# Two PSUM banks for the keys of a graph network's search, written one half ahead, and two banks instead of three for its early dense units

## What was changed

Keys of a pair's first half go to bank 6, of its second half to bank 3 (before, both to bank 3). TensorE starts with the keys of pair 0's first half, and wherever it wrote the keys of a half it now writes those of the half after it; it waits for the matches of the half before the last one, where it had waited for the last. ScalarE writes `side` one pair ahead. The early units use banks 4 and 5 only: turn and turn back share 4, the hidden layer writes 5 and 4, the output layer 5; the turn now waits for the end of the unit before (`ares_ok`), and the hidden layer no longer does.

```diff
--- before.py
+++ after.py
@@ -746,15 +746,16 @@
                     act.wait_ge(az2_ps, d)
                 for q in range(2):
                     act.wait_ge(ac1_ps, 2 * d + q + 1)
-                    act.activation(c1at[:, q, :], psum[5 + q][0:HC, 0:UE], ACT.Gelu, bias=bc1[:, 0:1])\
+                    act.activation(c1at[:, q, :], psum[5 - q][0:HC, 0:UE], ACT.Gelu, bias=bc1[:, 0:1])\
                         .then_inc(ac1_ok, 1)
 
             def gelu_out_early(d):
                 act.wait_ge(az2_ps, d + 1)
                 if d >= 1:
                     act.wait_ge(aback_ps, d)
-                act.activation(g2at[:, :], psum[4][:, 0:UE], ACT.Gelu, bias=bc2[:, 0:1]).then_inc(ag2_ok, 1)
-
+                act.activation(g2at[:, :], psum[5][:, 0:UE], ACT.Gelu, bias=bc2[:, 0:1]).then_inc(ag2_ok, 1)
+
+            sides(0)
             for k in range(STEPS):
                 js, qs = ATTEND_AT.get(k, ()), SEARCH_AT.get(k, ())
                 if 1 <= k <= EARLY:
@@ -763,8 +764,8 @@
                     square_early(k)
                 if k < PAIRS:
                     square_edges(k)
-                if qs:
-                    sides(qs[0])
+                if qs and qs[0] + 1 < PAIRS:
+                    sides(qs[0] + 1)
                 if js and js[0] >= 1:
                     square_last(js[0] - 1)
                 if k < EARLY:
@@ -776,7 +777,8 @@
                 if k in chunk_at:
                     exps(chunk_at[k])
                 for q in qs[1:]:
-                    sides(q)
+                    if q + 1 < PAIRS:
+                        sides(q + 1)
                 if k < EARLY:
                     turned_early(k)
                     gelu_hidden_early(k)
@@ -1071,7 +1073,7 @@
                 dve.wait_ge(key_ps, half + 1)
                 if half >= 1:
                     dve.wait_ge(found_ok, half)
-                ps = psum[3][0:P, 0:TE * P1].rearrange("p (j d) -> p j d", d=P1)
+                ps = psum[6 - 3 * s][0:P, 0:TE * P1].rearrange("p (j d) -> p j d", d=P1)
                 for j in range(TE):
                     t = TP * q + TE * s + j
                     dve.scalar_tensor_tensor(out=match[:, j, :], in0=ps[:, j, 0:P], scalar=src_key[:, t:t + 1],
@@ -1141,7 +1143,7 @@
                     dve.wait_ge(avar_ok, d + 2)
                 elif d >= 1:
                     dve.wait_ge(d_ares, 32 * d)
-                dve.tensor_tensor(resa[:, :, :].rearrange("p j d -> p (j d)"), psum[5][0:P, :],
+                dve.tensor_tensor(resa[:, :, :].rearrange("p j d -> p (j d)"), psum[4][0:P, :],
                                   s1a[:, :, :].rearrange("p j d -> p (j d)"), ALU.add).then_inc(ares_ok, 1)
 
             mark = [0]
@@ -1535,14 +1537,14 @@
             def keys(q, s, chunks_before):
                 half = 2 * q + s
                 pe.wait_ge(side_ok, 2 * (q + 1))
-                if half >= 1:
-                    pe.wait_ge(match_ok, TE * half)
-                    pe.wait_ge(counts_ok, half)
-                if chunks_before:
+                if half >= 2:
+                    pe.wait_ge(match_ok, TE * (half - 1))
+                    pe.wait_ge(counts_ok, half - 1)
+                if s == 1 and chunks_before:
                     pe.wait_ge(weight_ok, chunks_before)
                 for i in range(TE):
                     e = slice((s * TE + i) * P, (s * TE + i + 1) * P)
-                    to = psum[3][0:P, i * P1:(i + 1) * P1]
+                    to = psum[6 - 3 * s][0:P, i * P1:(i + 1) * P1]
                     pe.matmul(to, side[0:RR, 0, e], key_diff[0:RR, 0, :], start=True, stop=False)
                     last = pe.matmul(to, side[0:RR + 1, 1, e], key_diff[0:RR + 1, 1, :], start=False, stop=True)
                 last.then_inc(key_ps, 1)
@@ -1588,6 +1590,7 @@
                 pe.wait_ge(ah1_ok, d + 1)
                 if d >= 1:
                     pe.wait_ge(ag2_ok, d)
+                    pe.wait_ge(ares_ok, d)
                 for i in range(TE):
                     last = pe.transpose(psum[4][:, i * P:(i + 1) * P],
                                         h1a[:, 2 * i:2 * i + 2, :].rearrange("p j d -> p (j d)"), ident[0:P, 0:P])
@@ -1595,26 +1598,30 @@
 
             def hidden_early(d):
                 pe.wait_ge(aturn_ok, d + 1)
-                if d >= 1:
-                    pe.wait_ge(ares_ok, d)
-                    pe.wait_ge(ac1_ok, 2 * d)
                 for q in range(2):
-                    pe.matmul(psum[5 + q][0:HC, 0:UE], wc1_bh[D:2 * D, :] if q else wc1_h[:, :],
+                    pe.matmul(psum[5 - q][0:HC, 0:UE], wc1_bh[D:2 * D, :] if q else wc1_h[:, :],
                               h1at[q * D:(q + 1) * D, :], start=True, stop=True).then_inc(ac1_ps, 1)
 
             def out_early(d):
                 pe.wait_ge(ac1_ok, 2 * d + 2)
                 for q in range(2):
-                    last = pe.matmul(psum[4][q * D:(q + 1) * D, 0:UE], wc2[:, :], c1at[:, q, :],
+                    last = pe.matmul(psum[5][q * D:(q + 1) * D, 0:UE], wc2[:, :], c1at[:, q, :],
                                      start=True, stop=True)
                 last.then_inc(az2_ps, 1)
 
             def back_early(d):
                 pe.wait_ge(ag2_ok, d + 1)
                 for i in range(TE):
-                    last = pe.transpose(psum[5][0:P, i * 2 * D:(i + 1) * 2 * D], g2at[:, i * P:(i + 1) * P], ident[:, :])
+                    last = pe.transpose(psum[4][0:P, i * 2 * D:(i + 1) * 2 * D], g2at[:, i * P:(i + 1) * P], ident[:, :])
                 last.then_inc(aback_ps, 1)
 
+            def keys_after(q, s, chunks_before):
+                if s == 0:
+                    keys(q, 1, chunks_before)
+                elif q + 1 < PAIRS:
+                    keys(q + 1, 0, chunks_before)
+
+            keys(0, 0, 0)
             for k in range(STEPS):
                 js, qs = ATTEND_AT.get(k, ()), SEARCH_AT.get(k, ())
                 c = chunk_at.get(k)
@@ -1622,7 +1629,7 @@
                 if c is not None:
                     logits_by_row(c, sum(len(SEARCH_AT[e]) for e in SEARCH_AT if e < k))
                 if qs:
-                    keys(qs[0], 0, chunks_before)
+                    keys_after(qs[0], 0, chunks_before)
                 if js:
                     turn_weighted(js[0], 0)
                 if c is not None:
@@ -1630,7 +1637,7 @@
                 if 1 <= k <= EARLY:
                     back_early(k - 1)
                 if qs[1:]:
-                    keys(qs[0], 1, chunks_before)
+                    keys_after(qs[0], 1, chunks_before)
                 if js:
                     turn_weighted(js[0], 1)
                 if c is not None:
@@ -1638,9 +1645,9 @@
                 if js:
                     project(js[0], 0)
                 if qs[1:]:
-                    keys(qs[1], 0, chunks_before)
+                    keys_after(qs[1], 0, chunks_before)
                 elif qs:
-                    keys(qs[0], 1, chunks_before)
+                    keys_after(qs[0], 1, chunks_before)
                 if k < EARLY:
                     turn_early(k)
                 if js:
@@ -1648,7 +1655,7 @@
                 if k < EARLY:
                     hidden_early(k)
                 if qs[1:]:
-                    keys(qs[1], 1, chunks_before)
+                    keys_after(qs[1], 1, chunks_before)
                 if js and js[0] >= 1:
                     turn_last(js[0] - 1)
                 if c is not None:
```

## What the kernel has to compute

```python
h = maximum(layernorm(x), 0)
x = x + attention_layer(h, src, dst)          # softmax over the edges of each dst, then tanh
h = maximum(layernorm(x), 0)
# second layer, for every edge (i = src, j = dst)
m = gelu(gelu([h[i], h[j], edge_attr] @ W_m1 + b_m1) @ W_m2 + b_m2)
boxes = segment_sum(m, j)                     # per node
x = x + gelu(gelu([h, boxes] @ W_c1 + b_c1) @ W_c2 + b_c2)
```

## Where the time went without the edit

| | us |
|---|---|
| median of 3 runs (1670.65 to 1675.0) | 1671.67 |
| the profiled execution, its own time | 1669.08 |
| its span in the trace | 1667.3 |
| busy: TensorE / VectorE / ScalarE / GpSimd | 1007.8 / 1177.6 / 797.2 / 1061.4 |

### Its profile

One profiled execution on the slowest core, in us unless ns is written; L12 is line 12 of the kernel. 1 busy time (PEld: TensorE's weight loads), 2 busy tenths in 40 slices (PEclk: granted clock), 3 DMA queues, 4 the chain that ended last, 5 costly groups with the idle time before them and its releaser, 6 DMA issues.

```text
span 1667.3 us, 14781 instructions
## 1 busy us (share of the span) xinstructions
PE 1007.8 (60%) x3848; PEld 574.9 (34%) x3848; DVE 1177.6 (71%) x1855; ACT 797.2 (48%) x1143; POOL 1061.4 (64%) x808
## 2 busy tenths in 40 slices
PE   1444545555555455444417888888888688888810
PEld 1433425344443454433413333333333222222200
DVE  4555568787789568799859999999999555555400
ACT  1223242423334222333326766666666588888700
POOL 7788788867676555700048787878780047777777
PEclk9755566555555655555557888878788789999955
DMA  3222323333333322232255666666575323333211
GB/s 77 59 69 61 73 56 83 86 77 73 81 76 73 72 60 61 63 68 56 51 114 123 158 149 163 157 161 153 142 173 141 98 66 81 81 81 80 67 18 18
DMA packets 141151, 150.07 MB, mean 90 GB/s; under 512 B 104595, under 2 KB 106727, under 8 KB 141070
## 3 DMA queue, kind: packets, MB, share of 16 engines
q1 hardware_dynamic: 102670, 123.36, 29.7%
q0 software_dynamic: 38400, 25.78, 8.7%
HBM read 90.93 MB, written 58.00 MB: 89 GB/s over the span
## 4 chain that ended last, share of the span: by engine, by line
PE 32%; DVE 30%; issue 17%; ACT 11%; POOL 7%; DMA 2%; SPq 1%; DVEq 0%; ACTq 0%
POOL out_dram L662 6%; PE psum_all L1676 4%; PE psum_all L1546 4%; PE psum_all L1706 4%; PE psum_all L1547 3%; ACT side L692 3%; DVE acc L1211 3%; PE psum_all L1741 3%; DVE match L1077 3%; ACT c1t L818 2%; PE psum_all L1695 2%; PE psum_all L1761 2%; DVE e_prod L1031 2%; DVE n_sum L1355 2%; DVE x1n L1352 2%
## 5 line engine op out<-in xcount | busy, mean ns | idle before, releaser
L651 POOL DMA_INDIRECT keep<-table,table_i x200 | 313.8, 1569 | 243.4 <-issue 243.4
L662 POOL DMA_INDIRECT out_dram<-keep,last_idx x200 | 240.4, 1202 | 163.5 <-DVE keep L1477 91.7
L637 POOL DMA_INDIRECT keep<-in_x_dram,src_i x200 | 246.6, 1233 | 134.7 <-DVE psum_all L1008 74.4
L640 POOL DMA_INDIRECT keep<-in_x_dram,dst_i x200 | 259.4, 1297 | 61.0 <-issue 61.0
L1546 PE MATMUL psum_all<-key_diff,side 100*125 100x126 f32 x400 | 126.3, 417 | 196.4 <-ACT side L692 190.9
L1077 DVE SCALAR_TENSOR_TENSOR match<-psum_all,src_key,count_row 125x125 f32<-125x125 f32 x200 | 55.3, 339 | 175.6 <-PE psum_all L1547 175.6
L1546 PEld LDWEIGHTS psum_all<-key_diff,side 100*125 100x125 f32 x400 | 100.7, 310 | 227.7 <-ACT side L692 195.1
L1676 PE MATMUL psum_all<-c1t,wc 96*64 96x500 f32 x336 | 139.2, 795 | 1.6 <-ACT c1t L818 1.6
L1706 PE MATMUL psum_all<-h1t,wc_bh 64*96 64x500 f32 x168 | 96.3, 654 | 49.1 <-ACT c1t L818 49.1
L818 ACT ACTIVATE c1t<-psum_all,bc 96x500 f32<-96x500 f32 x168 | 105.7, 667 | 40.8 <-PE psum_all L1706 39.0
L1522 PE MATMUL psum_all<-ident,wh 125*65 125x125 f32 x200 | 51.8, 411 | 118.5 <-DVE acc L1211 83.6
(11 more groups left out here) (199 smaller groups left out, 2523.3 us busy)
## 6 DMA issues: line engine op xcount, KB each, us to landing
xn<-in_x_dram SPq DMA_DIRECT2D x42, 480.0 KB
out_dram<-resn SPq DMA_DIRECT2D x42, 480.0 KB
src_b<-src_dram SPq DMA_DIRECT2D x25, 390.6 KB
decay<-decay_dram SPq DMA_DIRECT2D x25, 253.9 KB
last_dram<-last_t SPq DMA_DIRECT2D x50, 125.0 KB, 3.1
last_b<-last_dram SPq DMA_DIRECT2D x25, 250.0 KB, 5.9
same_b<-same_dram SPq DMA_DIRECT2D x25, 250.0 KB, 6.7
fill_dram<-fill SPq DMA_DIRECT2D x25, 250.0 KB, 4.4
```

What stands on the lines that cost most here:

```text
L637: pool.indirect_dma_start(out=keep[:, t, 0, :], out_offset=None, in_=x, in_offset=bass.IndirectOffsetOnAxis(ap=src_i[:, t:t + 1], axis=0)) ...
L640: pool.indirect_dma_start(out=keep[:, t, 1, :], out_offset=None, in_=x, in_offset=bass.IndirectOffsetOnAxis(ap=dst_i[:, t:t + 1], axis=0)) ...
L651: pool.indirect_dma_start(out=keep[:, t, 0, :], out_offset=None, in_=table, in_offset=bass.IndirectOffsetOnAxis(ap=table_i[:, t:t + 1], ax ...
L662: pool.indirect_dma_start(out=out, out_offset=bass.IndirectOffsetOnAxis(ap=last_idx[:, t:t + 1], axis=0), in_=keep[:, t, 0, :], in_offset= ...
```

## Forecast, written ahead of the run

VectorE's waits for keys (175.6 us) set the loop's pace, with GpSimd's gathers capping the gain: 136 us up to step 20's sums + 7 for step 20 - 8 for close pairs = 135 us, or 1537 us, between 1515 and 1572.

## Measured

Faster: a run takes 8.3% less time than it did.

| | before | after |
|---|---|---|
| median, us | 1671.16 (1670.05 to 1675.0, 4 runs) | 1533.22 (1532.17 to 1533.42, 4 runs) |
| ratio, 95% interval | | 0.917 (0.9154 to 0.9185) |
| profiled execution, us | 1669.08 | 1533.06 |
| its span, us | 1667.3 | 1531.2 |
| busy: TensorE / VectorE / ScalarE / GpSimd, us | 1007.8 / 1177.6 / 797.2 / 1061.4 | 997.2 / 1175.7 / 797.0 / 1070.9 |

A forecast was written before the change was run, and what follows sets the result against it.

The forecast's parts named there:

- VectorE's wait for the keys lay on the path that sets the end, nearly all of it would go: First-part loop, ahead of VectorE's matches: 175.6 us of idle time, all released by keys, nearly all of which could go.
- GpSimd's gathers come up as the next pace and cap the gain: GpSimd's gathers: of 134.7 + 61.0 us idle only 74.4 waited for VectorE; a pair costs some 25 us.
- The cap: 5 + 21 x 25 + 5 = 535 us for the sums of step 20, and 136 us of gain at most: Pair 20's gathers can't be there before about 535 us; its sums stood at 671.25, so at most 136 us gained.
- 8 us taken off because signs and keys of two pairs follow closely in a step: Steps in which two pairs' signs and keys follow closely: 8 us subtracted from the gain.
- VectorE alone would allow some 142 us: Up to step 20's sums, VectorE alone would allow a gain of some 142 us, against the gathers' 136.
- Step 20 gives 7 us more, and after it nothing changes: Step 20 gains some 7 us more; after it nothing changes but the start.
- The early units' new wait ends some ten microseconds ahead of their turn: Early dense units: the new wait for the unit before ends some ten microseconds ahead of their turn.
- The opposite case: TensorE's queue: keys ahead of early units hold up turn, hidden and output layers; some 1688 us, slower given 0.03.

## Looking back

### Why the prediction was right

**The main cause.** The time fell by 138 us, from 1671.16 to 1533.22, because the signs and the search keys are now written ahead, while VectorE still works on the half before and on other things. VectorE had stood 175.6 us ahead of its matches, waiting for keys, and stands 0.0 us there now; TensorE had stood 190.9 us ahead of its keys, waiting for ScalarE's signs, and stands 25.9 us there now. VectorE spends 39.5 us more in waiting for gathered rows (44.1 against 4.6 us), which leaves 136.1 us, as much as the spans differ.

**VectorE's wait for the keys lay on the path that sets the end, nearly all of it would go.** Right: all of it went. That it was this, and not the new order of the early dense units, was shown by that order alone in the kernel before: 1674.95 us, ratio 1.0005, with 179.2 us of waiting for keys left. And it takes the second bank: with the kernel after, but with the keys of a half held until the last half's matches were done, as one bank asks, the kernel took 1599.09 us, so the bank gives 66 us on top of the 72 us that the signs one pair ahead and the new order give (no run separates these two). There TensorE stood 150.9 us in front of keys, and the attention's projection, queued behind them, made VectorE wait 60.2 us where the kernel after waits 7.4.

**GpSimd's gathers come up as the next pace and cap the gain.** Right. Beforehand they cost nothing: with eight of a pair's sixteen gathers replaced from the fifth pair on by a plain transfer of other rows, the kernel before stayed at 1672.9 us, ratio 0.9996, and GpSimd only waited longer (331.0 us instead of 74.4). The same replacement in the kernel after gave 1502.46 us, 30.8 us less. The Trainium skill, in *Perfetto Trace Analysis*, section "DMA Optimizations", says that where descriptor generation is the bottleneck, "balancing DMAs across DMA-capable engines (sync, scalar, GPSIMD) may help". The two runs agree: moving rows from GpSimd to SyncE gave 30.8 us where GpSimd set the pace, and nothing where VectorE's wait for keys did. They moved the rows and also made the transfer a plain one, so they don't show what moving alone gives.

**The cap: 5 + 21 x 25 + 5 = 535 us for the sums of step 20, and 136 us of gain at most.** The form was right, the size off by 5.6 us: the sums started at 540.60 us. GpSimd began at 4.7 us, took 8 x (1.244 + 1.308) + 16 x 0.305 = 25.3 us a pair, and was through with 21 pairs at 536.2 us; the rows were there 4.4 us later. That a gather's data land after its row in the trace has ended is what the Trainium skill says too, in *Perfetto Trace Analysis*, section "DMA Instruction — SWDGE (GPSIMD)": the profiler's end is when the descriptors have been generated. The gain at this point was 671.25 - 540.60 = 130.65 us.

**8 us taken off because signs and keys of two pairs follow closely in a step.** This step failed. With no wait left ahead of a match, they cost nothing; 5.6 us were lost at this point, but to the gathers, whose pace was 25.3 us a pair and not 25. The two nearly made up for each other: that the sum (135 us) came out so near the 136.1 us of the spans is luck.

**VectorE alone would allow some 142 us.** This term was mis-sized, and the trace before could have shown it: of the 175.6 us of waits for keys, 168.2 lie ahead of step 20's sums. With half of the gathers taken off GpSimd, these sums started at 511.38 us, a gain of 159.9 us and not 142, although VectorE still waited 9.9 us more for rows than before (14.5 against 4.6). The cap of the gathers up to there cost 29 us (540.60 - 511.38) where the prediction saw 6. It was harmless only because the lower of the two limits was used.

**Step 20 gives 7 us more, and after it nothing changes.** Right: step 20 took 37.45 us before and 29.90 after, 7.55 us less; from step 21's sums to the end it was 958.6 us before and 960.7 after. So 130.65 + 7.55 - 2.1 = 136.1 us. The gain up to step 21's sums, 138.2 us, is 2.1 more than the waits account for, as VectorE was busy about 2 us less up to there (492.8 against 494.7 us); the 2.1 us lost behind it make the sum of the waits and the spans agree.

**The early units' new wait ends some ten microseconds ahead of their turn.** The sign was right, the size wrong: in a one-search step after, the unit before ended at 267.71 us and the turn began at 271.47, 3.8 us later; in step 2, with two searches, it was 2.0 us (91.20 and 93.22). The trace before could have shown some of it: 3.8 us in step 8 (315.18 and 318.94) and 6.9 in step 3 (163.53 and 170.40). The turn's own wait stayed the one for its input, so nothing was lost, but the room is a fifth to two fifths of what was said.

**The opposite case** was that the keys, now ahead of the early units in TensorE's queue, would hold up the work behind them. The kernel after doesn't show it. The run that holds the keys for the last half's matches does, and even that one is 72 us faster than before.

### What to carry to other kernels

When a consumer waits for a producer on another engine each time it comes by, give the next piece a bank of its own and write it one piece ahead, and look at what stands behind it in the producer's queue: with one bank's wait, 66 of the 138 us were lost, the largest part of it in VectorE's wait for the projection queued behind the keys. Before claiming the whole wait, work out the pace of the engine that is merely ahead (here 25 us for the sixteen gathers of a pair): it sets the cap, and an engine that waits in the profile before can be the one that sets the end after. Try the next change on top of the last, too: fewer gathers were worth nothing before and 30.8 us after.

### What was not expected of the hardware

GpSimd's gathers don't keep one pace. In steps 1 to 4 of the kernel after a pair took 24.1 us between two steps' sums, in most of steps 7 to 15 some 25.9. In the latter the chain that ended last shows, among gathers of 1.21 us, single ones of up to 2.5 (start, us, what; the longest one of three steps):

```profile
238.72 2.28 POOL keep L640
...
264.69 2.25 POOL keep L640
...
290.66 2.19 POOL keep L640
```

They and some smaller ones come at the same places of each step, 26 us apart. The timeline shows what runs on VectorE when they begin:

```profile
238.72 2.28 POOL L640 DMA_INDIRECT keep<-in_x_dram,dst_i  x1 [0.30 <-issue]
238.72 1.20 DVE L1033 SCALAR_TENSOR_TENSOR e_prod<-e_cen,att_vec 125x1024 f32<-125x1024 f32 x1
...
245.51 0.69 DVE L1137 TENSOR_TENSOR s1a<-x1a,h1a 125x512 f32<-125x512 f32 x1
245.85 1.44 POOL L640 DMA_INDIRECT keep<-in_x_dram,dst_i  x1 [0.31 <-issue]
...
252.02 0.69 DVE L1274 TENSOR_TENSOR keep<-x_dst,h_last 125x512 f32<-125x512 f32 x1
252.14 1.65 POOL L640 DMA_INDIRECT keep<-in_x_dram,dst_i  x1 [0.30 <-issue]
```

All three gathers end 1.08 or 1.09 us after the VectorE instruction beside them. It is so throughout this trace: 41 of the 400 gathers begin inside, and at least 0.15 us before the end of, one of four VectorE instructions whose two inputs both lie in SBUF, the core's on-chip memory (lines 1033, 1137, 1239 and 1274), and 39 of these end 1.08 to 1.09 us after it. Of the 63 gathers that begin in the same way inside a match, `e_cen` or `resa`, which read PSUM (lines 1079, 1018 and 1146), none took over 1.22 us. Up to the last one for step 20, the gathers took together 23 us more than 1.21 us each; as an estimate from this sum, that much of the cap would be gone if none were lengthened. No run moved these instructions, so that they hold the gathers up is read from the trace and not shown by an experiment.
